# A four-layer kernel on eight cores: the grams of a state-space scan as one rounded pass each, with their operands stacked through DRAM, and six dummy multiplies moved behind four transposes

## The chip, the cores and the metric

One Trainium2 chip, all eight NeuronCores of it (two dies of four cores). Each core works on its own copy of the program: core c takes image c // 2 of four, the odd cores with the image turned end for end, and writes one half of that image's tokens. The cores do not speak to each other. The metric is the device time of one launch, in microseconds, of the slowest core; the median of several launches is compared.

## The reference, cut to what matters

Four residual layers on x of shape (4, 96, 32, 32). Layer 0 is a pooled bilinear convolution, layers 2 and 3 are linear attention and a feed-forward part in a narrow format. The change is in layer 1, whose inner part is a selective scan in four directions over 1024 tokens:

```python
xs = jnp.stack([xf, xf[..., ::-1], xt, xt[..., ::-1]], axis=1)
dbc = jnp.einsum('bkcl,krc->bkrl', xs, x_proj_w)
dlt, b, c = (dbc[:, :, :R], dbc[:, :, R:R + N], dbc[:, :, R + N:])        # R = 6, N = 16
dlt = jax.nn.softplus(einsum(dlt, dt_proj_w) + dt_proj_b)
dA = dlt[..., None] * A_log[None, :, :, None, :]
phi = jnp.exp(-jnp.cumsum(dA, axis=3))
dbx = dlt[..., None] * jnp.swapaxes(b, 2, 3)[:, :, None] * xs[..., None]
h = phi * jnp.cumsum(dbx / (phi + 1e-12), axis=3)
y = jnp.einsum('bkdln,bknl->bkdl', h, c) + Ds[None, :, :, None]
```

With these inputs the decay is so small that the kernel's test picks a branch in which phi is taken as one. Then y(l) = sum over m <= l of (C(l) . B(m)) v(m), with v = dlt * x: a product of a 128 by 128 gram (C . B), a triangular mask and v within a chunk of 128 tokens, plus a state carried between chunks.

## The kernel before, in words

The engines' programs are written out by hand, one block for each of SyncE (`sp`), TensorE (`pe`), ScalarE (`act`), VectorE (`dve`) and GpSimd (`pool`), with named semaphores (`ev[...]`) between them; there is no scheduler. What stands in an engine's block runs in that order.

Layer 1 goes through these stages:

- `layer1_in`: in-projection and a depthwise convolution; then the x-projection (L652, L653) leaves B and the time-step rows of all four directions in `pa` and the C rows in `pb`. The rows of one direction are 32 partitions apart: 16 of B (or C), 6 of the time step, one of ones. ScalarE and VectorE copy them to SBUF: `T_b` (L1062, L1442) and two zero-padded copies of C, `T_c[0]` with the first two directions in partitions 0 to 63 (L1455) and `T_c[1]` with the last two in partitions 64 to 127 (L1457). GpSimd clears both with two memsets (L1823) ahead of that.
- 16 turns (`TURNS`, L659 to L682): transposes (L676) and the time-step product (L681) on TensorE, exp on ScalarE (L1078), `VT` = v on VectorE (L1418). In turns 4 and 9 ScalarE also makes `T_bp[b]`, a copy of `T_b` in which every second block of 32 partitions is zeroed by a mask (L1069).
- The chain of states `HS` over the chunks (L698 to L715), with small products of 32 columns of weights (L713) in turn with those of the gate (L693). After it TensorE reads the flag that picks the branch (L937 to L942).
- `flat_scan`: for each of the eight chunks c, TensorE makes the gram of chunk c + 1 (L728: for b in 0, 1 one fp32 product of `T_bp[b]` with both `T_c` side by side, 128 x 256), VectorE multiplies the four 128 x 128 blocks by the masks into `GM` (L1482), and TensorE applies them: six products into `px` (L752, L753, four of them with 128 columns of moving data and 128 columns of weights or 64) and three of 192 columns into `pa` or `pb` (L759, L760, L761). L753 and L760 are the products with the carried state; they contract over all 128 partitions of `HS` and of the padded `T_c`. An fp32 product stands in the trace as two records, a rounded-format one (`float32r`) as one.
- Then the transposed half is added (L767, L768), the branch ends, VectorE takes statistics (L1503), ScalarE and VectorE normalize the first four chunks (`first_rows` L1146, `row_norm` L1527), TensorE transposes them back (`from_rows`, L811 and L812), and `layer1_out` goes on: `columns` on ScalarE (L1153), the gate on VectorE (`gated`, L1592), the first product of the next convolution (`first`, L819 and L820). Where TensorE has nothing to do, `keep_warm(n)` (L513) issues n bf16 products of 512 columns on a tile of zeros, which nobody reads; they are L516 in the trace. There are six ahead of `from_rows` (L944) and three behind it (L823).

SyncE's queue issues nothing between the load of the last weights (L473) and the store of the result (L433).

## Time and profile before

| | us |
|---|---|
| median of three runs (lowest, highest) | 270.7 (269.29, 270.93) |
| the profiled execution, its time | 270.39 |
| its span, first to last instruction, on the slowest core (6) | 268.6 |
| spans of the eight cores | 267.3 to 268.6 |
| busy on core 6: TensorE / VectorE / ScalarE / GpSimd | 247.4 / 175.0 / 84.9 / 47.6 |

The profile gives engine by engine what was busy and what ended each idle stretch, and it follows the chain of work that ended last back through the program. PE is TensorE's multiply, PEld its weight load, DVE VectorE, ACT ScalarE, POOL GpSimd, SPq SyncE's queue. Each row of a timeline gives start (us), length (us), engine, line, operation, output<-inputs, shapes, count, and in brackets the idle time before it with what ended it. On a TensorE row the first shape is that of the weights, rows * columns, and the second is the moving data. The TensorE records overlap since their ends are modelled; the starts are what to read. The granted clock is 0.98 of full speed on all cores in the mean.

### The profile page before, as it was taken

The page shows a single profiled execution, that of the slowest core. Times are in us where ns is not written, and L with a number is a line of the kernel's source. Part 1 is how long each engine was busy: PE and PEld are TensorE (multiplying, and loading weights), DVE is VectorE, ACT ScalarE, POOL GpSimd, SP SyncE. Part 2 cuts the span into 40 slices and gives each one's busy share as a digit, 9 for nine tenths or more (in the row PEclk, how much of TensorE's full clock was granted, in tenths as well). Part 3 has the DMA queues.
Part 4 walks back from the last instruction along what each step waited for, and adds up shares of the span by engine and source line. Part 5 has one row for each costly group of instructions (what it writes and reads, how often), then busy time and mean ns, then how long its engine had stood idle before and what let it go on. Part 6 is the DMA issues. An engine that isn't in the chain of part 4 may idle for free.

```text
span 268.6 us, 2835 instructions; the slowest of 8 cores (267.3 to 268.6 us)
## 1 busy us (share of the span) xinstructions
PE 247.4 (92%) x994; PEld 133.1 (50%) x1000; DVE 175.0 (65%) x380; ACT 84.9 (32%) x186; POOL 47.6 (18%) x36
## 2 busy tenths in 40 slices
PE   6779999999999999998999999979999999788782
PEld 2344444444433434455645898866444358336530
DVE  4959957676663559759743434156899747778654
ACT  4333000000003059648735111133674522172112
POOL 5045085780000207500000000000028000000000
PEclk9999999999999999999999999999999999979979
DMA  6986999968680000000000000000000000000001
GB/s 162 263 222 196 249 295 335 309 202 252 174 239 4 0 1 0 0 0 2 0 1 0 2 0 2 2 6 2 0 0 4 0 0 0 0 2 0 1 0 29
DMA packets 5187, 19.88 MB, mean 74 GB/s; under 512 B 848, under 2 KB 1200, under 8 KB 4784
## 3 DMA queue, kind: packets, MB, share of 16 engines
q1 hardware_dynamic: 4944, 19.40, 25.2%
q10 hardware_dynamic: 224, 0.25, 0.3%
q8 instruction: 9, 0.15, 0.2%
q14 instruction: 10, 0.08, 0.1%
HBM read 17.88 MB, written 0.98 MB: 70 GB/s over the span
## 4 chain that ended last, share of the span: by engine, by line
PE 79%; DVE 10%; ACT 3%; DMA 2%; issue 2%; SPq 0%; DVEq 0%; ACTq 0%
PE px L570 23%; PE px L618 9%; PE px L681 4%; PE px L752 3%; PE pc L728 3%; PE pb L713 2%; PE pa L841 2%; PE pc L676 2%; DMA stack<-p_low 2%; PE px L753 1%; PE pa L693 1%; PE pa L516 1%; PE pa L550 1%; PE pb L516 1%; PE px L693 1%
## 5 line engine op out<-in xcount | busy, mean ns | idle before, releaser
L570 PE MATMUL px<-ring,wsym 128*96 128x512 f32 x144 | 64.4, 592 | 0.0
L570 PEld LDWEIGHTS px<-ring,wsym 128*96 128x96 f32 x144 | 23.4, 163 | 32.1 <-issue 28.5
L1391 DVE TENSOR_TENSOR ring<-rep,ring 128x1024 f32<-128x1024 f32 x12 | 15.9, 1329 | 8.0 <-DMA ring<-pool_dram 8.0
L1029 ACT ACTIVATE arena<-pack 128x128 f32<-128x128 f32 x6 | 1.9, 388 | 58.0 <-DMA bkv<-b_kv_dram 58.0
L1411 DVE SCALAR_TENSOR_TENSOR pa<-arena,pack,pa 128x480 f32<-128x480 f32 (+2 forms) x21 | 18.5, 882 | 0.7
L1482 DVE TENSOR_TENSOR ring<-pc,pack 128x512 f32<-128x512 f32 x8 | 5.5, 691 | 14.4 <-PE pc L728 14.4
L516 PE MATMUL pc<-idle 128*128 128x512 bf16 x45 | 12.9, 424 | 1.4 <-POOL idle L1800 1.3
L618 PE MATMUL px<-arena,ring 128*128 128x512 f32 x32 | 13.9, 592 | 0.0
L1391 DVE TENSOR_TENSOR ring<-rep,pc 128x1024 f32<-128x1024 f32 x9 | 10.9, 1217 | 4.0 <-PE px L570 3.5
L1809 POOL TENSOR_TENSOR arena<-arena 128x480 f32<-128x480 f32 (+2 forms) x6 | 8.0, 1341 | 29.3 <-DMA arena<-pairs_dram 17.8
L681 PE MATMUL px<-pack,arena 128*128 128x384 f32 x32 | 13.1, 490 | 0.0
L1838 POOL MEMSET arena<- 128x204 f32 x2 | 0.6, 320 | 66.2 <-PE pb L768 66.1
L1391 DVE TENSOR_TENSOR ring<-rep,pb 128x1024 f32<-128x1024 f32 x8 | 9.5, 1210 | 3.6 <-PE pb L550 2.0
L1845 POOL TENSOR_TENSOR arena<-arena 128x1024 f32<-128x1024 f32 x3 | 7.1, 2365 | 19.9 <-ACT arena L1184 19.7
L618 PE MATMUL px<-arena 128*128 128x512 f32 x24 | 10.6, 596 | 0.0
L752 PE MATMUL px<-ring,arena 128*128 128x128 f32 (+1 forms) x64 | 10.2, 281 | 0.0
L1418 DVE TENSOR_TENSOR arena<-arena 128x384 f32<-128x384 f32 x16 | 8.6, 555 | 2.1 <-ACT arena L1078 1.9
L1814 POOL TENSOR_TENSOR wsym<-wsym,arena 128x480 f32<-128x480 f32 (+2 forms) x5 | 9.7, 1949 | 0.7
L618 PEld LDWEIGHTS px<-arena,ring 128*128 128x128 f32 x32 | 6.1, 189 | 7.7 <-issue 7.7
L1107 ACT ACTIVATE arena<-px 128x256 f32<-128x256 f32 x4 | 2.4, 612 | 23.0 <-PE px L753 23.0
L1472 DVE COPY arena<-pb 16x192 f32<-16x192 f32 x14 | 5.0, 359 | 6.9 <-PE pb L713 6.9
L1391 DVE TENSOR_TENSOR ring<-rep,pa 128x1024 f32<-128x1024 f32 x6 | 7.2, 1219 | 3.3 <-PE px L570 3.3
(312 smaller groups left out, 485.2 us busy)
## 6 DMA issues: line engine op xcount, KB each, us to landing
ring<-pool_dram SPq DMA_DIRECT2D x12, 512.0 KB, 6.9
pack<-pack_dram SPq DMA_DIRECT2D x6, 527.5 KB, 7.0
arena<-pairs_dram SPq DMA_DIRECT2D x3, 960.0 KB, 11.0
arena<-pairs_dram SPq DMA_DIRECT2D x2, 1152.0 KB, 13.2
arena<-pairs_dram SPq DMA_DIRECT2D x1, 1344.0 KB, 16.0
pool_dram<-pooled SPq DMA_DIRECT2D x6, 128.0 KB, 2.7
arena<-pairs_dram SPq DMA_DIRECT2D x1, 576.0 KB, 8.3
stack<-p_high SPq DMA_DIRECT2D x3, 128.0 KB, 3.4
```

The source lines that it names most:

```text
L516: mm(bank, idle[:, 0:128], idle[:, :], start=True, stop=True)
L570: return mm(px[0:C, h * HL:(h + 1) * HL], wsym[0:n, t * C:(t + 1) * C], slot(t, n)[:, h * HL:(h + 1) * HL], start=(t == 0), stop=(t == NPA ...
L618: last = mm(img(px[:, :])[:, 16 * h:16 * h + 16, :], diag[:, n * 128:(n + 1) * 128], pad[:, dy + 16 * h:dy + 16 * h + 16, dx:dx + HW], sta ...
L681: mm(q, chunk(T_b, i % NCH), W["w_dt"][:, 2 * E * turn:2 * E * (turn + 1)], start=True, stop=True) \
L728: last = mm(pc[:, o:o + 2 * CH], chunk(T_bp[b], c), T_cc[:, :, c * CH:(c + 1) * CH], start=True, stop=True)
L752: mm(dst, VT[:, NCH + c, b, e], g[:, b, 1, :], start=(b == 0), stop=False)
L1391: v.tensor_tensor(slot(n), row(rep, block), second, mul).then_inc(ev["pair_pp"], 1)
L1411: own(v.scalar_tensor_tensor(out, src, weight(t), out, mul, add))
L1418: v.tensor_tensor(VT[:, i, :, :], DLT[:, i % 4, :, :], both, mul).then_inc(ev["d_v"], 1)
L1809: g.tensor_tensor(part[2], part[2], part[3], ALU.mult).then_inc(ev["pair_wt"], 1)
L1814: g.tensor_tensor(w_pair, w_pair, part[2], ALU.add).then_inc(ev["wsym_late"], 1)
L1845: g.tensor_tensor(c2_acc[2], c2_acc[2], c2_prod[t % 2], ALU.add).then_inc(ev["tap_add"], 1)
```

## The change

B and C are no longer held as whole fp32 operands for the gram. ScalarE rounds `T_b` and later the single, unpadded `T_c` to the high parts (in turns 3 and 9, in place of the masked copies), GpSimd subtracts to get the low parts, and SyncE writes all four to a DRAM tensor and reads them back restacked: `B_stacks` holds for each direction high and low of each of the 16 rows, twice; `C_stacks` holds the high part twice, then the low part twice, so that a contraction over 64 partitions gives all four partial products. The other half of the partitions is cleared by GpSimd. Each gram is then one `float32r` pass of 128 x 256 in place of an fp32 product. TensorE waits for the eight loads (`bc_in`, 128) ahead of the branch. The two products with the carried state contract over 64 partitions (`HS[64:128]` with `T_c[64:128]`, `HS[0:64]` with `T_c[0:64]`), since `T_c` has no zeros any more. The memsets cover 64 partitions x 2048 in place of 128 x 1024. The six dummies move from ahead of `from_rows` into `layer1_out`, behind it, in place of the three there. The chains of semaphores of one engine are merged (`own_a`, `own_b`, `own_c` to one or two).

```diff
-        T_cc = ring[:, 0:2 * L].rearrange("p (t l) -> p t l", t=2)
-        T_c = [ring[:, 0:L], ring[:, L:2 * L]]
-        T_bp = [ring[:, 2 * L:3 * L], ring[:, 3 * L:4 * L]]
+        T_c = ring[:, L:2 * L]
+        B_split = [rows(5), rows(17.5)]
+        C_split = [rows(23), ring[:, 0:L]]
+        B_stack = [B_stacks[:, b * L:(b + 1) * L] for b in range(2)]
+        C_stack = C_stacks[:, :].rearrange("p (b t l) -> p b t l", b=2, t=2)
...
+            def split_out(i, ready, count):
+                sp.wait_ge(ev[ready], count)
+                if i < 2:
+                    sp.dma_start(split_dram[0, :, i, :], B_split[i]).then_inc(ev["bc_out"], 16)
+                else:
+                    twice = C_split[i - 2].rearrange("p (v l) -> p v l", v=1).broadcast_to([128, 2, L])
+                    sp.dma_start(split_dram[i - 1], twice).then_inc(ev["bc_out"], 16)
+
+            def stacks_in(first):
+                def source(first, d):
+                    return bass.AP(tensor=split_dram.tensor, offset=(128 * first + Q * d) * 2 * L, ap=[[256 * L * first, 2], [L, 2 * N], [1, L]])
+
+                sp.wait_ge(ev["bc_out"], 32 * (first + 1))
+                for t in range(2):
+                    for b in range(2):
+                        dst = C_stack[:, b, t, :] if first else B_stack[b]
+                        sp.dma_start(dst[64 * t:64 * t + 64, :].bitcast(F32), source(first, 2 * t + b)).then_inc(ev["bc_in"], 16)
...
+            for first in range(2):
+                split_out(2 * first, "bc_hi", first + 1)
+                split_out(2 * first + 1, "bc_lo", first + 1)
+                stacks_in(first)
             store()
...
-                        last = mm(pc[:, o:o + 2 * CH], chunk(T_bp[b], c), T_cc[:, :, c * CH:(c + 1) * CH], start=True, stop=True)
+                        last = mm(pc[:, o:o + 2 * CH], chunk(B_stack[b], c), C_stack[:, b, :, c * CH:(c + 1) * CH],
+                                  start=True, stop=True)
...
-                        last = mm(dst, HS[:, c, e], chunk(T_c[1], c), start=False, stop=True)
+                        last = mm(dst, HS[64:128, c, e], chunk(T_c, c)[64:128, :], start=False, stop=True)
...
-                    mm(y, chunk(T_c[0], c), HS[:, c, :], start=False, stop=False, skip_group_check=True)
+                    mm(y, chunk(T_c, c)[0:64, :], HS[0:64, c, :], start=False, stop=False, skip_group_check=True)
...
-                keep_warm(3, pa[:, HL:L])
+                keep_warm(6, pa[:, HL:L])
...
                 pe.wait_ge(ev["flag"], 2)
+                pe.wait_ge(ev["bc_in"], 128)
...
                 pe.wait_ge(ev["z_sb"], 4)
-                keep_warm(6, px[:, HL:L])
                 from_rows(range(0, 2), 0)
...
-                    if i in (4, 9):
+                    if i in (3, 9):
...
-                        b = i // 8
-                        fn(T_bp[b], T_b, ACT.Copy, scale=KC["k_mark"][:, 2 + b:3 + b]).then_inc(ev["tb_nat"], 1)
+                        if i == 9:
+                            act.wait_ge(ev["tc_sb"], 2)
+                        fn((B_split, C_split)[i // 8][0].bitcast(F32R), (T_b, T_c)[i // 8], ACT.Copy).then_inc(ev["bc_hi"], 1)
...
+            for i, (whole, (high, low)) in enumerate(((T_b, B_split), (T_c, C_split))):
+                pool.wait_ge(ev["bc_hi"], i + 1)
+                g.tensor_tensor(low.bitcast(F32R), whole, high, ALU.subtract).then_inc(ev["bc_lo"], 1)
```

TensorE, the third chunk of `flat_scan` before: the gram of chunk 3, then the products of chunk 2 (a name is the output's buffer, then the inputs'; the shape is the output's; `w_gm` says that a masked gram is there, `z_sb` that a PSUM bank is free).

```order
L728 MATMUL pc<-ring 128x256 [waits w_gm]
L728 MATMUL pc<-ring 128x256
L752 MATMUL px<-ring,arena 128x128 [waits z_sb,w_gm]
L752 MATMUL px<-ring,arena 128x128
L753 MATMUL px<-ring,arena 128x128
L752 MATMUL px<-ring,arena 64x128 x2
L753 MATMUL px<-ring,arena 64x128
L759 MATMUL pa<-arena,ring 128x192 [waits z_sb]
L760 MATMUL pa<-arena,ring 128x192
L761 MATMUL pa<-arena,ring 128x192
```

And the same place now.

```order
L759 MATMUL pc<-C_stacks,B_stacks 128x256 [waits w_gm]
L759 MATMUL pc<-C_stacks,B_stacks 128x256
L783 MATMUL px<-ring,arena 128x128 [waits z_sb,w_gm]
L783 MATMUL px<-ring,arena 128x128
L784 MATMUL px<-ring,arena 128x128
L783 MATMUL px<-ring,arena 64x128 x2
L784 MATMUL px<-ring,arena 64x128
L790 MATMUL pa<-arena,ring 128x192 [waits z_sb]
L791 MATMUL pa<-arena,ring 128x192
L792 MATMUL pa<-arena,ring 128x192
```

Nothing moved; only the operands differ. The output's shape does not show the rows of the weights: in the built program the array is set to 128 rows by 128 columns for all of these before but L752 and L753 with 64 columns (128 by 64). Now L784 is 64 rows by 128 columns and, with 64 columns, 64 by 64; L791 is 64 by 128.

TensorE behind the branch, before, from its end to the first product of the convolution (`lm_na`, `lm_n` count normalized chunks, `lm_u` gated pieces).

```order
L941 UNCONDITIONAL_BRANCH
L516 MATMUL px<-idle 128x512 [waits z_sb]
L516 MATMUL px<-idle 128x512 x5
L811 MATMUL pc<-pack,arena 128x128 [waits lm_na,z_sb]
L812 MATMUL px<-pack,arena 64x128
L811 MATMUL pc<-pack,arena 128x128 [waits lm_na]
L812 MATMUL px<-pack,arena 64x128
L811 MATMUL pc<-pack,arena 128x128 [waits lm_n,z_sb]
L812 MATMUL px<-pack,arena 64x128
L811 MATMUL pc<-pack,arena 128x128 [waits lm_n]
L812 MATMUL px<-pack,arena 64x128
L516 MATMUL pa<-idle 128x512 x3
```

And now, from the first transpose on.

```order
L842 MATMUL pc<-pack,arena 128x128 [waits lm_na,z_sb]
L843 MATMUL px<-pack,arena 64x128
L842 MATMUL pc<-pack,arena 128x128 [waits lm_na]
L843 MATMUL px<-pack,arena 64x128
L842 MATMUL pc<-pack,arena 128x128 [waits lm_n,z_sb]
L843 MATMUL px<-pack,arena 64x128
L842 MATMUL pc<-pack,arena 128x128 [waits lm_n]
L843 MATMUL px<-pack,arena 64x128
L547 MATMUL pa<-idle 128x512 x6
L850 MATMUL pa<-arena,pack 128x256 [waits lm_u]
```

The transposes now come first and the dummies after them; there are six dummies in all here where there were nine.

SyncE's queue, now, from the last load of weights to the store of the result; before, L440's store came right behind the load of `bkv`.

```order
L480 DMA bkv<-b_kv_dram 128x192 x2
L486 DMA split_dram<-arena 128x1024 [waits bc_hi]
L486 DMA split_dram<-arena 128x1024 [waits bc_lo]
L500 DMA B_stacks<-split_dram 64x1x1024 [waits bc_out]
L500 DMA B_stacks<-split_dram 64x1x1024 x3
L489 DMA split_dram<-arena 256x1x1024 [waits bc_hi]
L489 DMA split_dram<-ring 256x1x1024 [waits bc_lo]
L500 DMA C_stacks<-split_dram 64x1x1024 [waits bc_out]
L500 DMA C_stacks<-split_dram 64x1x1024 x3
L440 DMA out_dram<-xb 96x512 [waits fo]
```

Twelve DMAs are new. The stores of C stand behind the loads of B, and the loads of C behind everything.

## Rows read from the trace of the kernel before

**Rows 1.** The page, part 4: the chain that ended last, by engine.

```profile
PE 79%; DVE 10%; ACT 3%; DMA 2%; issue 2%; SPq 0%; DVEq 0%; ACTq 0%
```

**Rows 2.** The same chain in order of time, scan only: start us, us, what.

```profile
149.28 0.63 PE px L752 x4
...
152.11 0.86 PE pc L728 x4
...
155.61 0.86 PE pc L728 x4
...
175.76 0.45 PE pa L767 x2
```

**Rows 3.** Timeline of TensorE in the third chunk, single starts.

```profile
156.87 0.28 PE L753 MATMUL px<-ring,arena 128*128 128x128 f32 x1
157.23 0.49 PE L752 MATMUL px<-ring,arena 128*64 128x128 f32 x3
...
157.67 0.27 PE L753 MATMUL px<-ring,arena 128*64 128x128 f32 x1
...
158.14 0.33 PE L759 MATMUL pa<-arena,ring 128*128 128x192 f32 x1
```

**Rows 4.** Timeline of TensorE where weights of four rows follow weights of 96.

```profile
90.36 0.40 PE L626 MATMUL pc<-pack 96*96 96x288 f32 x1
...
90.96 0.32 PE L627 MATMUL pc<-pack 4*128 4x192 f32 x1
```

**Rows 5.** The chain again: rounded-format products of layer 0, 512 columns each.

```profile
45.29 0.47 PE pa L550 x2
```

**Rows 6.** Source view of L550: its weight loads, ns min/median/max.

```profile
L550 PEld LDWEIGHTS pa<-stack,one_hot x12: 186/190/193, 20.9 to 73.7; 96*128 96x128 f32 x12
```

**Rows 7.** Timeline at the start of the scan.

```profile
147.29 1.99 PE L728 MATMUL pc<-ring 128*128 128x256 f32 x8
...
148.46 0.69 DVE L1482 TENSOR_TENSOR ring<-pc,pack 128x512 f32<-128x512 f32 x1 [1.47 <-PE pc L728]
```

**Rows 8.** Timeline from the end of the branch to the next convolution.

```profile
180.30 0.91 ACT L1146 ACTIVATE arena<-pa,stats 128x192 f32<-128x192 f32 x2 [0.82 <-DVE stats L1522]
...
181.19 0.98 PEld L516 LDWEIGHTS px<-idle 128*128 128x128 bf16 x6 [1.81 <-issue]
...
182.49 0.27 PE L811 MATMUL pc<-pack,arena 128*128 128x128 f32 x1
...
183.37 0.81 PE L516 MATMUL pa<-idle 128*128 128x512 bf16 x3
...
184.71 0.70 PE L819 MATMUL pa<-arena,pack 128*128 128x256 f32 x2 [0.53 <-DVE ring L1592]
```

**Rows 9.** Timeline: SyncE's issues, GpSimd's two-input operations, ScalarE's masked copies.

```profile
26.96 1.84 SPq L457 DMA_DIRECT2D rep<-pool_dram  x3
...
36.42 2.19 POOL L1814 TENSOR_TENSOR wsym<-wsym,arena 128x480 f32<-128x480 f32 x1
...
101.83 4.86 POOL L1830 TENSOR_TENSOR arena<-arena 128x1024 f32<-128x1024 f32 x2 [8.33 <-ACT arena L1047]
...
120.67 1.14 ACT L1069 ACTIVATE ring<-arena,pack 128x1024 f32<-128x1024 f32 x1
...
125.99 1.14 ACT L1069 ACTIVATE ring<-arena,pack 128x1024 f32<-128x1024 f32 x1
```

**Rows 10.** The DMA view: issues, count, KB each, us from issue to landing.

```profile
x<-x_dram SPq DMA_DIRECT2D x1, 192.0 KB, 3.1
...
out_dram<-xb SPq DMA_DIRECT2D x1, 192.0 KB, 2.1
```

**Rows 11.** Windows while weights load; last three numbers: granted clock, DMA share, GB/s.

```profile
66.00:68.00 2.00, 2.00 (x7) 0.78 (x5) 1.44 (x2) 0.00 (x0) 0.00 (x0) 1.00 1.03 364
72.00:76.00 4.00, 4.00 (x12) 1.78 (x11) 2.11 (x2) 0.00 (x0) 0.00 (x0) 1.00 0.95 224
76.00:80.00 4.00, 4.00 (x11) 1.51 (x10) 2.77 (x3) 0.00 (x0) 0.00 (x0) 1.00 0.86 275
```

More of the change, by code:

```diff
@@ L190 @@
     *"pair_mm".split(),
-    *"pad_zero inproj in_copied in_first tap tap_add conv_diag conv conv_pe xi0 xi1 x_wh".split(),
+    *"pad_zero inproj in_copied in_first tap tap_add conv_diag conv conv_pe xi0 xi1 x_wh bc_hi bc_lo bc_out bc_in".split(),
     *"proj tb_nat tb_wh tc_sb d_tr d_xb d_xv d_mm d_ex d_v".split(),
@@ L200 @@
     *"w_g w_gm w_y w_o w_r y_tr".split(),
-    *"s_mm s_abs s_x s_exp s_u s_dv s_sel s_bc s_act s_step s_acc s_ys s_own".split(),
+    *"s_mm s_abs s_x s_exp s_u s_dv s_sel s_bc s_act s_step s_acc s_own".split(),
     *"lm_st lm_ve lm_rs lm_off lm_na lm_n lm_tr lm_e lm_u".split(),
@@ L213 @@
     *"b_tr b_rs b_r b_n b_na b_back b_xn b_xna up up16 up_r up8 dn dn16 fo".split(),
-    *"dve_a dve_b dve_c act_a act_b act_c".split(),
+    *"dve_a dve_b act_a".split(),
 ]
@@ L260, in four_layers @@
         x0 = sb("x0", [C, L])
+        with ExitStack() as under:
+            C_stacks = under.enter_context(nc.sbuf_tensor("C_stacks", [128, 4 * L], F32R))
+            under.enter_context(nc.sbuf_tensor("pooled_and_T_c", [128, 3 * L], F32))
+            B_stacks = under.enter_context(nc.sbuf_tensor("B_stacks", [128, 2 * L], F32R))
         rep = sb("rep", [128, 4 * L])
@@ L786, in full_scan @@
                         pe.wait_ge(ev["s_sel"], at + 1)
-                        for p, t in ((pa, T_b), (pb, T_c[d // 2])):
+                        for p, t in ((pa, T_b), (pb, T_c)):
                             for h, cs in halves:
@@ L966, in _ @@
             fn = nc.scalar.activation
-            own_a = Chain(act, ev["act_a"])
-            own = Chain(act, ev["act_b"])
-            own_c = Chain(act, ev["act_c"])
+            own = Chain(act, ev["act_a"])
             def group_norm(g, own):
@@ L980, in token_scale @@
                 act.wait_ge(ev["a_ve"], 2 * k + "ab".index(g) + 1)
-                own_c(fn(ln_rs, ln_var, ACT.Ln))
+                own(fn(ln_rs, ln_var, ACT.Ln))
                 fn(ln_rs, ln_rs, ACT.Exp, scale=-0.5).then_inc(ev[g + "_rs"], 1)
@@ L1001, in layer0 @@
                 fn(spots(HOT_ROWS, 8), whole(pair, 8), ACT.Copy).then_inc(ev["one_hot"], 1)
-                group_norm("g0", own_a)
+                group_norm("g0", own)
                 act.wait_ge(ev["pool_rows"], 1)
@@ L1254, in layer1 @@
                     full_scan()
-                first_rows(own_a)
+                first_rows(own)
                 layer1_out()
@@ L1316, in token_statistics @@
                 n = 4 * len(which)
-                own_c(last)
+                own(last)
                 for c in range(n):
                     last = v.bn_aggr(out=mv[:, c, :], in_=st[:, 6 * c:6 * c + 6])
-                own_c(last)
+                own(last)
                 v.tensor_scalar(ln_var, mv[:, :, 1], LN_EPS, None, add).then_inc(ev[done], 1)
@@ L1643, in attention @@
                 dve.wait_ge(ev["a_rs"], k + 1)
-                refine(own_c).then_inc(ev["a_r"], 1)
+                refine(own).then_inc(ev["a_r"], 1)
                 dve.wait_ge(ev["a_r"], k + 1)
@@ L1678, in feed_forward @@
                 dve.wait_ge(ev["b_rs"], k + 1)
-                own_c(refine(own_c))
+                own(refine(own))
                 v.scalar_tensor_tensor(ln_off, mv[:, :, 0], -1.0, ln_rs, mul, mul).then_inc(ev["b_r"], 1)
@@ L1821, in _ @@
             pool.wait_ge(ev["g_sum"], 2)
-            for t in T_c:
-                g.memset(t, 0.0).then_inc(ev["x_wh"], 1)
+            for t in range(2):
+                g.memset(C_stack[64 * t:64 * t + 64, :, 1 - t, :].bitcast(F32), 0.0).then_inc(ev["x_wh"], 1)
+            pool.wait_ge(ev["x_wh"], 2)
             for t in range(1, POOL_TAPS_1):
@@ L1866, in build @@
     pooled = nc.dram_tensor("pool_dram", (3, 2 * Q, L), F32, kind="Internal").ap()
+    parts = nc.dram_tensor("split_dram", (3, 128, 2, L), F32, kind="Internal").ap()
     packed = nc.dram_tensor("pack_dram", (128, NPACK), F32, kind="ExternalInput").ap()
-    four_layers(nc, x, out, pooled, packed, w, k)
+    four_layers(nc, x, out, pooled, parts, packed, w, k)
 def constants():
```

14 lines of the change are left out of this document (5 added, 9 removed).

## The prediction

> **What bounds the kernel now.** I read the page's chain first, then that chain in order of time, then timelines of the places the change touches, then windows and the DMA view. The chain is TensorE for 79% of the span [rows 1], and through the scan it is nothing else: a gram of 0.86 us closes each chunk, and chunks follow each other at 155.61 - 152.11 = 3.50 us [rows 2]. So what TensorE saves or spends in a chunk counts in full, eight times. In front of the scan TensorE is bound by the chain of states, behind it by an exchange with VectorE and ScalarE. All sums are made against the profiled execution, 270.39 us (span 268.6, 1.8 around it); the median of the runs is 270.7, 0.3 more.
>
> **The grams.** A rounded product of 512 columns takes 0.47 / 2 = 0.235 us in the chain [rows 5], so one of 256 takes some 0.11 and a gram's two 0.22, in place of 0.86: 0.64 less. Its weight load lasts 0.19 us [rows 6]; if none of it hid, the two would take 2 x (0.19 + 0.11) = 0.60, 0.26 less. I take 0.64, since the 128-column products of the scan stream 0.11 each (four from 157.23 to 157.67 [rows 3]) behind a load apiece. Six grams (chunks 2 to 7) save 6 x 0.64 = 3.8. The first two do not save all: TensorE reaches the first at 147.29, VectorE's mask of it starts 148.46 and ends 149.15 [rows 7], and the first masked product starts at 149.28 [rows 2]. With the gram 0.65 shorter, the mask is done 0.65 sooner and TensorE waits for it: 0.6 saved, the second gram behind cover. Together -4.4 us, with bounds -5.1 (all eight in full) and -2.2 (0.26 for six, 0.6).
>
> **The 64-row products.** Here the change costs. In the third chunk TensorE goes from weights of 128 columns to weights of 64 and back. The last record before the first switch starts 156.87, and the second one after it 157.23: two intervals of 0.11 would be 0.22, and they took 0.36, so 0.14 went into the switch. Back at 128 columns: 157.67 to 158.14 is 0.47, where 0.11 and one record of 192 columns (0.16) make 0.27: 0.20 [rows 3]. Both, 0.34, are just what 3.50 has over the sum of the streams. Rows switch as well as columns: L626 (96 rows, 288 columns, 0.24) starts 90.36 and L627 with 4 rows has its second record at 90.96, where 90.36 + 0.24 + 0.16 = 90.76: 0.20 lost, with no wait between them [rows 4]. Before, each chunk has two switches. Now the weights go 128x128, 64x128 (state into px), 128x64, 64x64 (state again), 128x128, 64x128 (state into y), 128x128: six switches, by these prices 0.20 + 0.14 + 0.14 + 0.20 + 0.20 + 0.20 = 1.08, against 0.34. That is 0.74 more for each chunk and 8 x 0.74 = +5.9 us. Fewer rows bring nothing back: a product takes its columns' time. Bounds: 0, if 64-row weights load ahead like the others, and 8 x 4 x 0.30 = +9.6, if each added switch costs half as much again.
>
> The rows show that TensorE pauses 0.14 to 0.20 us where the array's split changes [rows 3, 4]. The Trainium skill, TensorEngine Tiling (Array Packing), section Key Properties, says that changing the tiling mode, not just the tile, drains TensorE; the trace agrees for two kinds of change, and no row here has 64-row tiles. By that rule the sum is the one given; without it the change would be 5.9 us faster.
>
> **The dummies.** Behind the branch TensorE does nothing for 1.8 us that nothing but its own issue explains, until 181.19; then come six dummies in 1.30 us, and only at 182.49 the first transpose [rows 8], though ScalarE's first two chunks were done at 180.30 + 0.91 = 181.21. Without the dummies the transposes start some 0.1 after 181.19: -1.2. The idle stretch stays, since it is not the dummies'. What hides them now is the wait for the gate: they take 1.30 from 183.37 - 1.2, to 183.47, and the product behind them is due at 184.71 - 1.2 = 183.51 [rows 8], with 0.04 to spare. The chain behind shifts as a whole. Bounds: -1.3 and 0 (if another idle takes the place).
>
> **The stacks.** Twelve DMAs are new, on a queue that had none here, and TensorE waits for the last ahead of the branch. Behind that wait stands the whole scan, and VectorE and ScalarE wait for it in turn. The wait costs only what lies beyond 147.29 [rows 7]. I follow it. The first rounding is one turn earlier than 120.67, about 119.8, and takes 1.14: 120.9. GpSimd subtracts in 4.86 / 2 = 2.4 us, or in 1024 / 480 x 2.19 = 4.7 as beside VectorE in layer 0 [rows 9]. A store of 192 KB lands in 2.1 us, a load in 3.1 [rows 10]; at 275 GB/s 0.7 of each is bytes [rows 11], so 1.4 and 2.4 are fixed, about 0.5 of either behind the last byte. An issue takes 1.84 / 3 = 0.61 [rows 9]. With 275 GB/s and 3.2 us of GpSimd: low part of B at 124.1, stored at 127.4 (1.4 + 1.9), four loads issued till 129.8, then the two stores of C, which have long been ready (125.99 + 1.14 + 3.2 = 130.3 for the low one). Loads and stores are 3.1 MB in a row from 129.3, 11.5 us: 140.8, complete 141.3. The last four loads: first byte 143.2, 1.05 MB in 3.8, complete 147.5. That is 0.2 late. With 364 GB/s and 2.4 us it is 143 (nothing late), with 224 GB/s and 4.7 us 153 (5.6 late) [rows 11]. I take +0.3, near the middle one.
>
> **Small terms, at nothing.** The two ScalarE passes stay 1.14 long; the one at turn 3 sits where the one at turn 4 sat, under TensorE's stream. GpSimd's memsets double to about 3.7 us, but its next work comes 10 us later (start 101.83 [rows 9]). If the subtractions slowed VectorE's turns by a tenth, that would be up to 1 us; it is in the range.
>
> **Sum.** 270.39 - 4.4 + 5.9 - 1.2 + 0.3 = 271.0 us: no change that can be seen. About 1% is what a measurement of this kernel tells from none, so faster means below 268.0 and slower above 273.4.
>
> **Rivals.** (A) The row switches are free. TensorE queues weight loads and may load 64-row weights while the product before runs; then 5.9 goes and the time is 265.1. For it: 64 rows are no other column split, and only one place in the trace shows a row switch. Against it: that place shows the full 0.20 [rows 4]. The Trainium skill, TensorE: Matmul & The Clock Gate, section The mechanism (Part 3), says that a weight load whose row group does not conflict, or that goes to the background buffer, is pulled ahead of running multiplies; by that the switch would cost nothing. (B) The stacks land late, on the other side: SyncE issues in order, and the stores of C stand behind the loads of B. At 224 GB/s with a slow subtraction TensorE stands 5.6 us at 147.29, and the time is 271.0 + 5.3 = 276.3. It decides from 2.7 us of wait on. For it: all eight cores do this at once, and the 224 was measured under such load [rows 11]. Against it: the queue is empty otherwise, and half of the pieces would have to be slow. (C) The rounded weights don't hide: -2.2 in place of -4.4, 273.2. Against it: other loads of 0.19 us hide. That the dummies bring nothing (272.2) lies in the forecast's own range, 269.3 to 272.7.
>
> **How the numbers follow.** Forecast 0.54, A 0.22, B 0.15, C 0.09. Faster is A and a little of the forecast's edge with cheap switches: 0.25. Slower is B and some of C beyond 273.4: 0.19. Within 1%: 0.56. The range has to take in A's centre and reach above C into the early part of B: 264.8 to 274.2. It leaves most of B (0.12) and the far half of A's spread (0.07) out.
>
> **What would show it.** Right: the grams' records stand 0.11 us apart, the period of a chunk is 3.50 - 0.64 + 0.74 = 3.6 us, with an idle stretch of the weight loader ahead of each L784 and L791 and of the products behind them; the last loads of the stacks land between 143 and 149; the transposes L842 start right at the end of the idle stretch behind the branch. A period of 2.9 makes A right. An idle stretch of TensorE ahead of the first L759, released by a DMA of `C_stacks`, of over 1 us makes B right. A gram over 0.4 us makes C right. If the wait for `lm_u` starts later than the dummies' end, my cover for them is wrong.

## The result: slower by 21%

Over 4 runs the changed kernel takes 328.86 us (327.39 to 329.12); the kernel before took 270.49 us beside it (269.29 to 270.93). The ratio is 1.2144, 95% interval 1.2057 to 1.2231. The forecast was 271.0 us with a range of 264.8 to 274.2: the time lies 55 us above it. The profiled execution took 327.39 us, with a span of 325.1 on the slowest core (6). In some executions of any of these kernels some cores show a lower granted clock and end later; the ratios leave such executions out, but not here and in experiment 3, where half of them or more are of that kind.

The profile after. From its page, parts 2 and 4 (40 slices of 8.1 us; the chain that ended last, by engine), against [rows 1]:

```profile
PE   6999999999999996992000999999989999978873
...
PEclk9999999999999999997555555555599999999959
DMA  7879999674000012351111000000000000000000
...
PE 59%; DVE 14%; DMA 13%; SPq 4%; ACT 3%; issue 2%; POOL 1%; DVEq 0%; ACTq 0%
```

DMA, with its queue on SyncE, has gone from 2% to 17% of the chain. TensorE shows three empty slices with a DMA share of one tenth beside them, and ten slices at half the granted clock, seven of them with TensorE busy again. The chain in order of time from the first subtraction to the scan, on the slowest core (start us, us, what), stands where [rows 7] had TensorE walk straight from the states into its grams:

```profile
119.82 2.36 POOL arena L1866
...
122.20 2.83 DMA split_dram<-arena
...
130.52 5.22 SPq L489
...
135.79 18.42 DMA split_dram<-ring
...
155.87 22.21 DMA C_stacks<-split_dram
178.08 1.15 issue
179.24 0.80 PE pc L759 x2
```

SyncE's queue in the same stretch (timeline: start, us, what is issued), to be held against the 0.61 us an issue of [rows 9] and the 2.1 to 3.1 us to landing of [rows 10]:

```profile
119.77 2.76 SPq L486 DMA_DIRECT2D split_dram<-arena  x2
125.05 5.42 SPq L500 DMA_DIRECT2D B_stacks<-split_dram  x4
130.52 5.22 SPq L489 DMA_DIRECT2D split_dram<-arena  x1
135.79 2.31 SPq L489 DMA_DIRECT2D split_dram<-ring  x1
154.22 5.27 SPq L500 DMA_DIRECT2D C_stacks<-split_dram  x4
```

The store of C's low part, issued at 135.79, landed at 154.20, and the last load of 256 KB took 22.21 us. Windows of the same core, against [rows 11] (last three numbers: granted clock, DMA share, GB/s):

```profile
127.00:135.00 8.00, 7.57 (x38) 4.69 (x38) 7.50 (x13) 5.29 (x18) 2.48 (x1) 1.00 0.12 42
137.00:141.00 4.00, 4.00 (x30) 1.73 (x29) 1.75 (x5) 1.56 (x5) 0.00 (x0) 1.00 1.02 400
...
157.00:177.00 20.00, 0.00 (x0) 0.00 (x0) 0.00 (x0) 0.00 (x0) 0.00 (x0) 0.50 0.13 50
...
151.00:179.00 28.00, 0.00 (x0) 0.00 (x0) 0.00 (x0) 0.00 (x0) 0.00 (x0) 0.50 0.11 42
179.00:232.00 53.00, 52.41 (x161) 36.25 (x162) 9.26 (x35) 4.11 (x8) 0.00 (x0) 0.50 0.00 1
```

This is the reading that finds the cause. While only loads of stacks run (157 to 177) the share of the 16 DMA engines is 0.13 = 2/16, at 50 GB/s. The stores of C run at 1.02 and 400 GB/s for four microseconds (137 to 141). It is no lack of bandwidth. The share is a mean over the 16 engines; 0.13 reads as two that work without a pause and fourteen with nothing to do, and experiments 1 and 2 test that. Each load has a source of [2 repeats, 32 rows, L], so its slowest step has 2 elements. The stores of C spread over all 16 engines, but by this reading their pieces on the two engines queue behind the loads of B, and a store is done when its last piece is; so the store of 18.42 us is the loads' doing too. An estimate from these windows agrees: 1 MB of B at 50 GB/s from 125.7 on is 21 us, and two sixteenths of the stores' 2 MB another 5, which gives 152 for a store that landed at 154.2. In experiment 1, whose loads use all engines, the same store lands in 8.8 us on core 2. The Trainium skill, DMA: Bandwidth & Descriptors, section Why a DMA increments its semaphore by 16 and not by 1, says that the number of engines of a DMA is the largest up to 16 that divides the slowest dimension (of more than one element) of both access patterns; the trace agrees, 0.12 to 0.13 beside 2/16.

The second loss is in the last two rows. Behind the empty 28 us the granted clock is 0.50 (the 1.2 GHz level), and on this core it stays there through 53 us in which TensorE is busy for 52.41. In the scan a chunk takes nearly twice as long (timeline of TensorE, two starts of the same product one chunk apart, 6.48 us, against 3.50 in [rows 2] and 3.60 at full clock in experiment 1):

```profile
193.92 0.41 PE L783 MATMUL px<-ring,arena 128*128 128x128 f32 x1
...
200.40 0.42 PE L783 MATMUL px<-ring,arena 128*128 128x128 f32 x1
```

How long the half clock lasts differs from core to core. All eight cores have their first gram between 177.7 and 181.7, but the clock is back at 1.00 at about 198 on core 4, 204 on cores 0 and 7, 215 to 218 on cores 1, 2 and 3, 234 on core 5 and 235 on core 6, and the spans go from 309.0 (core 4) to 325.1 us (core 6). The metric takes the last of them. Windows of core 4:

```profile
179.00:197.00 18.00, 16.23 (x51) 11.53 (x52) 4.36 (x16) 1.02 (x2) 0.00 (x0) 0.50 0.00 1
199.00:232.00 33.00, 31.11 (x177) 22.76 (x176) 16.50 (x59) 10.30 (x21) 0.65 (x2) 1.00 0.01 3
```

A third, small one is in the turns. Timeline of GpSimd's two subtractions and of VectorE beside them:

```profile
119.82 2.35 POOL L1866 TENSOR_TENSOR arena<-arena 128x1024 fp32r<-128x1024 f32 x1 [7.32 <-ACT arena L1099]
127.59 2.48 POOL L1866 TENSOR_TENSOR ring<-ring,arena 128x1024 fp32r<-128x1024 f32 x1 [5.41 <-ACT arena L1099]
```

```profile
119.93 3.13 DVE L1447 TENSOR_TENSOR arena<-arena 128x384 f32<-128x384 f32 x2
...
123.32 1.01 DVE L1447 TENSOR_TENSOR arena<-arena 128x384 f32<-128x384 f32 x2
...
128.10 2.86 DVE L1447 TENSOR_TENSOR arena<-arena 128x384 f32<-128x384 f32 x2
```

Two of VectorE's products take 1.01 us, and 3.13 and 2.86 where a subtraction runs: about 2 us of waiting each time. The source view of these products (ns, min/median/max) and those of TensorE's transposes in the turns, before and now:

```profile
L1447 DVE TENSOR_TENSOR arena<-arena x16: 539/555/2661, 117.1 to 135.2; 128x384 f32<-128x384 f32 x16
L676 PE MATMUL pc<-pack,arena x48: 270/271/329, 116.1 to 132.3; 128*128 128x128 f32 x48
L707 PE MATMUL pc<-pack,arena x48: 270/271/330, 115.1 to 133.6; 128*128 128x128 f32 x48
```

From the first transpose to the last are 16.25 us before and 18.5 now, on every one of the eight cores: the turns are 2.2 us longer.

Behind the branch, against [rows 8]:

```profile
237.97 0.91 ACT L1176 ACTIVATE arena<-pa,stats 128x192 f32<-128x192 f32 x2 [0.82 <-DVE stats L1550]
...
238.66 0.30 PE L842 MATMUL pc<-pack,arena 128*128 128x128 f32 x1 [1.49 <-ACT arena L1176]
...
239.87 1.24 PE L547 MATMUL pa<-idle 128*128 128x512 bf16 x5
...
240.99 0.70 PE L850 MATMUL pa<-arena,pack 128*128 128x256 f32 x2
```

From ScalarE's first chunk to the first product behind it are 240.99 - 237.97 = 3.02 us, where there were 184.71 - 180.30 = 4.41. The granted clock is 1.00 here on all eight cores; experiment 5 shows what happens where it is not.

### The profile page after: what moved, and what is told of

It reads as the page before. It is cut to its first block, busy times and chain, and to the rows that moved or that the text cites. A ratio compares the mean times of both kernels' runs of the same rounds, so it can differ in the third digit from the quotient of the medians.

```text
span 325.1 us, 2812 instructions; the slowest of 8 cores (309.0 to 325.1 us)
## 1 busy us (share of the span) xinstructions
PE 273.4 (84%) x975; PEld 146.0 (45%) x981; DVE 178.9 (55%) x380; ACT 84.9 (26%) x186; POOL 54.1 (17%) x38
## 4 chain that ended last, share of the span: by engine, by line
PE 59%; DVE 14%; DMA 13%; SPq 4%; ACT 3%; issue 2%; POOL 1%; DVEq 0%; ACTq 0%
PE px L601 20%; DMA C_stacks<-split_dram 7%; DMA split_dram<-ring 6%; PE px L783 5%; DVE pa L1440 4%; PE px L784 3%; PE px L649 3%; SPq L500 2%; SPq L489 2%; DVE pb L1440 2%; PE pb L790 1%; PE pa L790 1%; PE pb L791 1%; PE pa L791 1%; PE pb L792 1%
## 5 line engine op out<-in xcount | busy, mean ns | idle before, releaser
L759 PE MATMUL pc<-C_stacks,B_stacks 128*128 128x256 f32 x16 | 6.5, 520 | 30.6 <-issue 30.6
L1440 DVE SCALAR_TENSOR_TENSOR pa<-arena,pack,pa 128x480 f32<-128x480 f32 (+2 forms) x21 | 18.5, 883 | 0.7
L759 PEld LDWEIGHTS pc<-C_stacks,B_stacks 128*128 128x128 f32 x16 | 4.9, 333 | 30.9 <-issue 30.9
L783 PE MATMUL px<-ring,arena 128*128 128x128 f32 (+1 forms) x64 | 17.5, 430 | 0.4 <-DVE ring L1510 0.4
L547 PE MATMUL pc<-idle 128*128 128x512 bf16 x45 | 14.3, 461 | 1.4 <-POOL idle L1827 1.3
L783 PEld LDWEIGHTS px<-ring,arena 128*128 128x128 f32 (+1 forms) x64 | 13.5, 274 | 2.4 <-issue 1.8
L1447 DVE TENSOR_TENSOR arena<-arena 128x384 f32<-128x384 f32 x16 | 12.4, 797 | 1.0 <-ACT arena L1108 1.0
L784 PE MATMUL px<-ring,arena 64*128 64x128 f32 (+1 forms) x32 | 11.8, 472 | 0.0
L707 PE MATMUL pc<-pack,arena 128*128 128x128 f32 x48 | 8.1, 276 | 2.8 <-DVE arena L1477 2.8
```

Of the source, the lines that this page charges most:

```text
L547: mm(bank, idle[:, 0:128], idle[:, :], start=True, stop=True)
L707: last = pe.transpose(p[:, o:o + 128], x, KC["k_id"][:, :])
L759: last = mm(pc[:, o:o + 2 * CH], chunk(B_stack[b], c), C_stack[:, b, :, c * CH:(c + 1) * CH], start=True, stop=True)
L783: mm(dst, VT[:, NCH + c, b, e], g[:, b, 1, :], start=(b == 0), stop=False)
L784: last = mm(dst, HS[64:128, c, e], chunk(T_c, c)[64:128, :], start=False, stop=True)
L1440: own(v.scalar_tensor_tensor(out, src, weight(t), out, mul, add))
```

## The experiments

Twelve kernels ran, the last chosen after the others. The kernel before was timed beside each on the same chip, with a median between 270.4 and 270.8 us.

**1. Each load in two pieces of 32 rows.** Theory: the loads run on 2 engines because of the 2 at the head of the source. Rivals: too many bytes, or too slow a queue.

```diff
-    return bass.AP(..., ap=[[256 * L * first, 2], [L, 2 * N], [1, L]])
+    return bass.AP(..., offset=... + 256 * L * first * v, ap=[[L, 2 * N], [1, L]])
...
-    sp.dma_start(dst[64 * t:64 * t + 64, :]..., source(first, 2 * t + b))
+    for v in range(2):
+        at = 64 * t + 32 * v
+        sp.dma_start(dst[at:at + 32, :]..., source(first, 2 * t + b, v))
```

> The changed kernel, with each of the eight stack loads cut into two DMAs of 32 rows whose slowest dimension is 32, where it was 2; same bytes, same order, 16 issues for 8. Theory 1 (a load whose slowest dimension is 2 runs on 2 of 16 DMA engines: 51 to 53 GB/s, share 0.13): the loads' windows show a share near 1, the last stack is there before TensorE is (148.6), no idle stretch, no half clock; time 270.4 + 2.4 (VectorE held by GpSimd's subtractions in the turns) - 4.4 + 5.9 - 1.3 = 273, 271 to 276. Rival 1 (the bytes of eight cores into and out of DRAM are slow as such, or reading what was just written is): the loads stay near 50 GB/s and the time stays over 310. Rival 2 (SyncE's queue: issues that take 3.6 to 5.2 us): with twice the issues the stacks come later still, over 330.

Measured: 275.52 us over all five executions, ratio 1.0164 (1.0117 to 1.0211), that is +4.4 us. 53 us are back with the same bytes and twice the issues. Windows of core 2 (its columns as above), where the stores of C and the loads of C run:

```profile
133.00:137.00 4.00, 4.00 (x23) 1.93 (x21) 2.64 (x8) 1.76 (x7) 0.00 (x0) 1.00 1.02 403
141.00:143.00 2.00, 2.00 (x17) 0.92 (x14) 0.74 (x3) 0.67 (x3) 0.00 (x0) 1.00 0.97 256
```

The loads now have a share of 0.97, and the clock is 1.00 in both windows. The bytes and the queue are out. What is left is the number of engines, or the number of DMAs in flight, which experiment 2 parts. The time is in the expected range (271 to 276), above its centre of 273. The profiled execution took 285.64 us, since its core 5 is late: its TensorE waits 1.07 us ahead of the first gram and then goes at a granted clock of 0.50 from 152 to 179, and it ends at 283.5; the other seven end at 269.8 to 271.9.

**2. As many and as small loads, slowest step of 2 kept.** The rows of a stack are only taken in another order, the same for B and C.

```diff
+    offset=... + N * L * u, ap=[[256 * L * first, 2], [L, N], [1, L]]
...
+    for u in range(2): at = 64 * t + 32 * u
```

> The changed kernel with 16 stack loads of 32 rows and 128 KB, as many and as large as in e1_loads_32, but each with a slowest step of 2 elements in its source (2 x 16 rows). It tells the shape of the source from the number and size of the DMAs. Theory (a load whose slowest step has 2 elements runs on 2 of the 16 DMA engines): as slow as the changed kernel, first gram about 179, 325 to 333 us, DMA share 0.13 while the loads run. Rival (more and smaller DMAs were what helped e1_loads_32): 275.5.

Measured: 326.79 us (325.66 to 329.71). Window of core 2 while only loads run, and its first gram at 178.9:

```profile
158.00:176.00 18.00, 0.00 (x0) 0.00 (x0) 0.00 (x0) 0.00 (x0) 0.00 (x0) 0.50 0.13 52
```

Sixteen loads of 128 KB in both kernels, 51 us between them: it is the shape of the source, since number, size and bytes are the same. The rival falls.

**3. The wait filled with dummy products.** 145 dummies ahead of TensorE's wait keep it busy; the stacks are as late as in the changed kernel.

```diff
+    keep_warm(145)
     pe.wait_ge(ev["bc_in"], 128)
```

> The changed kernel, with 145 more dummy products (0.213 us each at full clock, 31 us) ahead of TensorE's wait for the stacks; loads as slow as they were. Theory (the 31 us idle stretch took the granted clock to half, and the scan paid for it): the clock stays at full, a chunk takes some 3.6 us in place of 6.47, the stacks land at the same 178, and the time is 328.9 less 8 x 2.87 = 23 and less some 3 us around it: 302, 299 to 306. Rival (the half clock has another cause, such as the load of the scan itself): over 320.

Measured: median 313.01 us (306.27 to 323.28), ratio 1.158 (1.1509 to 1.1652), above the 299 to 306 that were expected; the profiled execution took 306.27. Its windows on the slowest core (4):

```profile
149.00:180.00 31.00, 31.00 (x145) 13.99 (x144) 0.00 (x0) 1.07 (x2) 0.00 (x0) 1.00 0.12 45
181.00:230.00 49.00, 45.91 (x241) 32.40 (x242) 23.26 (x79) 12.16 (x24) 0.65 (x2) 0.97 0.01 2
```

The loads are as slow as before (45 GB/s), the clock stays at 1.00 through the wait, and the first gram starts at 181.5. From there to the end of the span are 304.1 - 181.5 = 122.6 us, where the changed kernel needs 325.1 - 179.24 = 145.9. So the half clock cost 23.3 us of the profiled execution, on the core where it lasted longest; on core 4 of the changed kernel the same stretch is 128.6 us, so there it cost 6. By the medians the kernels are only 328.86 - 313.01 = 15.9 apart. The profile was of the fastest of four executions. In each of the other three a single core ended at 309.0 to 321.1 us with a granted clock of 0.93 to 0.97, and the other seven at 300.6 to 304.6, as in the profiled one. Why that core's clock was lower is open: these executions left no trace.

**4. The 64-row products alone, in the kernel before.**

```diff
-    last = mm(dst, HS[:, c, e], chunk(T_c[1], c), ...)
+    last = mm(dst, HS[64:128, c, e], chunk(T_c[1], c)[64:128, :], ...)
...
-    mm(y, chunk(T_c[0], c), HS[:, c, :], ...)
+    mm(y, chunk(T_c[0], c)[0:64, :], HS[0:64, c, :], ...)
```

> The kernel before, with only the two products with the carried state cut to 64 rows (its padded C has zeros in the others). Theory (each change of the array's row split costs 0.14 to 0.20 us): a chunk of the scan takes 3.50 + 0.74 = 4.24 us, the time is 270.4 + 5.9 = 276.3 (275 to 277.5). Rival (64-row weights load ahead, switches free): 3.50 and 270.4.

Measured: 276.68 us, ratio 1.0231 (1.0202 to 1.0259), that is +5.9 us. The chain in order of time, two grams a chunk apart:

```profile
152.34 0.86 PE pc L728 x4
...
156.56 0.86 PE pc L728 x4
```

4.22 us, in place of 3.50: 0.72 for four added switches. The term of the prediction (0.74 a chunk, 5.9 in all) stands, and rival A, that they are free, falls.

**5. The dummies alone, in the kernel before.**

```diff
-    keep_warm(3, pa[:, HL:L])
+    keep_warm(6, pa[:, HL:L])
     pe.wait_ge(ev["lm_u"], 1)
...
-    keep_warm(6, px[:, HL:L])
```

> The kernel before, with only the six dummies moved behind the four transposes in place of the three there. Theory: the first transpose follows the end of the idle stretch behind the branch at once, 1.2 to 1.3 us earlier, all behind it shifts: 269.2. Rival (the wait for the gate only moves, dummies end too late): 270.4.

Measured: 269.66 us, ratio 0.9964 (0.9945 to 0.9983), that is -1.0 with an interval of -0.5 to -1.5, about as expected. But the cores of the profile differ. Timeline of TensorE on core 2, then on core 7, the slowest: the dummies and the product behind them.

```profile
181.15 1.46 PE L516 MATMUL pa<-idle 128*128 128x512 bf16 x6
182.49 0.70 PE L819 MATMUL pa<-arena,pack 128*128 128x256 f32 x2
```

```profile
181.75 2.77 PE L516 MATMUL pa<-idle 128*128 128x512 bf16 x6
184.31 0.67 PE L819 MATMUL pa<-arena,pack 128*128 128x256 f32 x2
```

On core 7 the granted clock is 0.51 from 181.0 to 184.5, the six dummies take twice their time, and the product starts at 184.31 though the gate's first piece was ready at 182.69. From the first transpose to that product are 3.80 us there and 3.32 on core 6, 2.24 to 2.37 on the other six. Such a drop is not new: it stands on one core of eight in the kernel before (0) and in experiment 4 (1), with about 1.5 us lost. Over all profiles with the dummies behind the transposes it stands on 21 of 96 cores, and in eight of the twelve the slowest core is one of them. Whether their new place makes it more frequent is open.

**6. All products 128 rows again, on experiment 1.** The states are kept twice, each copy zero in the other's rows.

```diff
+    HS = [rows(16, 1.5) as before, rows(23, 1.5)]
...
-    mm(dst, HS[64:128, c, e], chunk(T_c, c)[64:128, :], ...)
+    mm(dst, HS[1][:, c, e], chunk(T_c, c), ...)
...
-    mm(y, chunk(T_c, c)[0:64, :], HS[0:64, c, :], ...)
+    mm(y, chunk(T_c, c), HS[0][:, c, :], ...)
```

> The kernel of e1_loads_32 with the states kept in two copies, each zero in the other's 64 rows, so that all products of the scan have 128 rows again; two memsets of 64 x 1536 more on GpSimd and one copy of 1.74 us more on VectorE ahead of the turns. Theory (four added switches cost 0.74 us a chunk, in this kernel too): 275.5 - 5.9 = 269.6 us (268.8 to 270.6; up to 0.4 of the copy may show), period of a chunk some 2.9 us. Rival: with the short grams another engine is late in the scan (VectorE's masks or ScalarE's), and the period doesn't fall below 3.3: 272.5.

Measured: 269.44 us, ratio 0.9955 (0.9931 to 0.9979): by the ratios 5.7 us less than experiment 1. Chain:

```profile
157.59 0.23 PE pc L761 x2
...
160.47 0.23 PE pc L761 x2
```

A chunk takes 2.88 us. The second copy of the states costs more than the 0.4 us that it was given: the turns start at 115.4 to 117.1 on the eight cores, 116.3 in the mean, in the changed kernel at 114.7 to 116.2, 115.4 in the mean. The slowest core of the profile (7, 268.6 us against 264.6 to 266.2) is again the one whose dummies run at half clock.

**7. The same with plain grams.** It prices the rounded format in place.

```diff
-    chunk(B_stack[b], c), C_stack[:, b, :, ...]
+    chunk(B_stack[b], c).bitcast(F32), C_stack[:, b, :, ...].bitcast(F32)
```

> The kernel of e6_full_rows with the stacks read in plain f32 by the grams (four passes for each product, as before the change); the loads are cut in 32-row pieces and the state products have 128 rows, as there. Against e6_full_rows this prices the gram term by itself. Prediction's theory: 6 x 0.64 + 0.6 = 4.4 us more than e6_full_rows, that is 269.6 + 4.4 = 274.0 us (273.0 to 274.8). Rival (rounded weight loads don't hide, 0.60 for a gram in place of 0.22): only 2.2 more, 271.8.

Measured: 274.03 us, 4.6 more than experiment 6. Chain:

```profile
157.83 0.86 PE pc L761 x4
...
161.34 0.86 PE pc L761 x4
```

3.51 against 2.88 is 0.63 a chunk (0.86 - 0.23); the prediction had 0.64 and 4.4 in all. The weight loads hide, and rival C falls.

**8 to 11. Where the subtractions stand, and what the transfers do.** Four kernels on the ground of experiment 6 try to win back the turns' time. In the first two each stack comes in one load of 64 rows, whose slowest step has 32 or 64 elements, and the parts of C are stored with their rows interleaved. Experiment 8 has B's low part from VectorE and C's from GpSimd after the turns, experiment 9 both from VectorE, C's at turn 11. Of experiment 8:

```diff
+    if i == 5:
+        dve.wait_ge(ev["bc_hi"], 1)
+        v.tensor_tensor(B_split[1], T_b, B_split[0], sub).then_inc(ev["bc_lo"], 1)
```

> The kernel of e6_full_rows with each stack load in one DMA over 64 rows whose slowest step has 32 or 64 elements, and GpSimd no longer subtracting beside the turns: the low part of B on VectorE at turn 5, that of C on GpSimd behind the last turn. Theory (a GpSimd subtraction holds a VectorE product for its whole length, 2.1 us each time, of which some 1.2 comes back to the path each time; VectorE has 4 us of waits in the turns for a subtraction of 1.2): 269.6 - 2.2 = 267.4 us (266.6 to 268.4); the last stack lands about 145. Rival 1 (the slower turns of after come from elsewhere, such as the DMAs): 269.6. Rival 2 (the later subtraction makes the stacks of C late): the first gram waits for a DMA past 147.5, 269 to 271.

> As e7_split_subtract, with both subtractions on VectorE, at turns 5 and 11. Theory (VectorE is busy 14.0 of 18.4 us of the turns, so 2 x 1.2 us fit into its waits): 267.4 us (266.6 to 268.4). Rival (TensorE, ScalarE and VectorE take turns so closely that VectorE's added time goes into the path in full): 269.0 to 269.8, nothing won against e6_full_rows.

Measured: 275.73 (ratio 1.0161, 1.0132 to 1.0190) and 276.03 us (1.0191, 1.0166 to 1.0216). Both expectations are missed by 8 us. The turns did shrink: TensorE's transposes run from 116.8 to 133.6 in experiment 9, from 117.1 to 135.6 in experiment 6. But the stacks came late. In experiment 9, SyncE issued the store of C's low part at 132.11 and the loads of C at 144.45, so the store took some 12 us; the first gram starts at 149.0 to 153.5, by core, and at 153.3 to 155.2 in experiment 8. Behind these waits of 1.4 to 7.2 us the granted clock is 0.50 for a stretch of the scan on all cores but core 2 of experiment 9, which waits 1.89 us; on core 7 of experiment 9 it is 0.50 from 152 to 158, and its scan takes 26.0 us against 24.0 in experiment 6. Rival 2 of experiment 8 is what happened, at a higher price than it was given.

Experiments 10 and 11 store C once, 512 KB a part in place of 1 MB, with loads of 32 rows; 10 subtracts on VectorE, 11 on GpSimd, and nothing else differs between the two.

```diff
-    twice = C_split[i - 2]....broadcast_to([128, 2, L])
-    sp.dma_start(split_dram[i - 1], twice)
+    sp.dma_start(split_dram[i // 2, :, i % 2, :], (B_split, C_split)[i // 2][i % 2])
...
+    steps = [[2 * L, N], [0, 2]] if first else [[L, 2 * N]]
```

> The kernel of e6_full_rows with the parts of C stored once (512 KB each in place of 1 MB; the load repeats them), loads of 32 rows, and both subtractions on VectorE at turns 5 and 11. In e7_split_subtract and e8_vector_subtract the turns' products took 16.9 us from first to last in place of e6_full_rows' 18.5, but the stores of C held the loads up till 143 to 145.5. Theory (those stores' bytes and their interleaved rows were the delay, the turns' gain is real): stores of C done by 136, last stack landed by 143, 269.4 - 1.6 = 267.8 us (267.0 to 268.6). Rival (the stacks are late however they are stored, by contention of eight cores): 269.5 or more, with TensorE waiting for a DMA ahead of the first gram.

> As e9_once_vector, with the two subtractions on GpSimd beside the turns as in the changed kernel. It prices the place of the subtractions by itself. Theory: no stack is late in either, so this is as fast as e6_full_rows, 269.4 us (268.6 to 270.2), 1.6 more than e9_once_vector; VectorE's product lasts some 2.6 us twice in the turns. Rival (the transfers beside the turns slow them): with half the bytes of C stored, the turns are shorter here too, and both come to 268.

Measured: 271.95 (1.0053, 1.0023 to 1.0082) and 270.35 us (0.9987, 0.9971 to 1.0003). Half the bytes of C gained nothing: the store of its low part still lands in 7.3 us (7.0 in experiment 6), and eight loads of B stand ahead of it on the queue; experiment 12 changes that. Experiment 10 takes the rival's side, and experiment 11 comes just above its range (268.6 to 270.2). Timeline of TensorE's first gram on the slowest core, and the windows ahead of it and around it:

```profile
151.37 1.21 PE L758 MATMUL pc<-C_stacks,B_stacks 128*128 128x256 f32 x4 [3.41 <-issue]
```

```profile
145.00:150.00 5.00, 2.95 (x21) 1.38 (x20) 1.17 (x4) 2.61 (x7) 0.00 (x0) 1.00 0.38 85
150.00:154.00 4.00, 2.28 (x9) 1.99 (x10) 1.71 (x6) 0.00 (x0) 0.00 (x0) 0.64 0.00 0
```

TensorE has nothing to do from 151.37 - 3.41 = 147.96 on; the DMA engines work for 0.38 of the window from 145 to 150. Behind it the clock is 0.64. The 1.6 us won in the turns made TensorE early, the data was not, and the clock fell as well: experiment 11, with the slower turns (18.5 us against 16.9) and no wait on any core, is 1.6 us faster.

**12. All stores ahead of all loads.** Experiment 10 with another order on SyncE, and VectorE's second subtraction at turn 10 in place of 11; the two are not told apart.

```diff
+    split_out(0, "bc_hi", 1)
+    split_out(1, "bc_lo", 1)
+    sp.wait_ge(ev["bc_out"], 32)
+    split_out(2, "bc_hi", 2)
+    split_out(3, "bc_lo", 2)
     for first in range(2):
-        split_out(2 * first, "bc_hi", first + 1)
-        split_out(2 * first + 1, "bc_lo", first + 1)
         stacks_in(first)
```

> The kernel of e9_once_vector with all four stores issued ahead of the loads of both stacks, and VectorE's second subtraction one turn earlier (10 in place of 11). In e9_once_vector the stores of C (issued at 131.6 and 132.1) stood behind eight loads of B on the DMA engines, the loads of C were issued at 140 to 145, and five cores show TensorE waiting at 147 to 150 and a granted clock of 0.5 to 0.6 behind it. Theory (that order of transfers ate the turns' gain): loads of C issued from 135.5 on, landed by 144, no wait ahead of the first gram at about 147.3, 269.4 - 1.6 = 267.8 us (266.8 to 268.6). Rival (eight cores' transfers together take until 147 or later in any order): 269.5 to 272, the gram again behind a DMA.

Measured: 268.59 us, ratio 0.9909 (0.9883 to 0.9935). SyncE's queue on the slowest core:

```profile
128.94 0.32 SPq L485 DMA_DIRECT2D split_dram<-pooled_and_T_c  x1
131.32 0.32 SPq L485 DMA_DIRECT2D split_dram<-ring  x1
131.68 3.99 SPq L499 DMA_DIRECT2D B_stacks<-split_dram  x8
137.19 5.35 SPq L499 DMA_DIRECT2D C_stacks<-split_dram  x8
```

The loads of C go out 2.8 us earlier than in experiment 10 (137.19 against 140.00), TensorE waits on no core ahead of the first gram, and this is the fastest kernel of the case: 1.8 us (0.9%) under the kernel before beside it, 3.4 us under experiment 10, at the upper end of what was expected. Its two slowest cores, 4 and 5 (266.5 and 267.0 us, the others 263.6 to 265.7), and core 6 have the half clock at the dummies, with 3.8 to 4.0 us from the first transpose to the product; no run tried to win that back.

## Why the prediction was wrong, step by step

**The stacks: the step that failed.** The prediction let the loads have 224 to 364 GB/s, since windows of layer 0 show these [rows 11], with a wait of 0.3 us and at worst 5.6. Those windows are of loads that use all engines. Their bandwidth doesn't carry over to a DMA with another source: the stack loads had 45 to 53 GB/s. TensorE had its last product of states at 147.5, idled from 148.6, and had its first gram at 179.24: a wait of 30.6 us. Experiments 1 and 2 show the shape of the source as the cause. Rival B had the place right (TensorE stands ahead of the branch, behind a DMA of `C_stacks`) and the reason wrong: it argued from contention and the order of the queue, and priced 5.6.

**The clock: a term left out.** Every term of the sum took TensorE's clock as 1.00. A long wait cost more than its length: 23.3 us by the traces of the changed kernel and experiment 3, on the slowest core. Against rival B's arithmetic this is what turns a wait of 30.6 us into a loss of 56. That the loss is so large is partly chance, the metric's: the clock came back 37 us earlier on core 4.

**The account.** In the profiled execution: 327.39 - 271.0 = 56.4 us over the forecast. The first gram is 179.24 - 147.6 = 31.6 late. From it to the end the changed kernel takes 145.9, the forecast 269.2 - 147.6 = 121.6: 24.3. Experiment 3, at full clock through the scan, takes 121.6 to 121.8 there on six of its cores, which is the forecast's figure, and 122.6 and 123.2 on cores 4 and 0, where the dummies met the half clock. So nearly all of the 24.3 is the clock. The 0.5 that remain lie outside the span (327.39 - 325.1 = 2.3, where 1.8 was taken).

**The subtractions: mis-sized.** They stood at nothing, with up to 1 us in the range. VectorE's product is held for the length of a subtraction, 2 us each time, and the turns are 2.2 us longer than before (18.5 against 16.25). Of these, 1.6 go when VectorE does the two (16.9 in experiments 9 and 10, and experiment 11, which differs from 10 in nothing else, has 18.5); the other 0.6 were not parted. On the slowest core only 1.2 us of it show ahead of the scan (last state product 147.5 against 146.3), as its turns happened to start 1.0 earlier than those of core 6 before. The Trainium skill, SBUF — State Buffer, section SBUF: two separate sides, says that VectorE and GpSimd share a port pair that one instruction holds to its end, and that a VectorE operation with two inputs in SBUF takes part in it; the trace agrees: 2661 ns for the held product, 555 for the median.

**The grams: confirmed.** 0.63 a chunk and 4.6 us in all (experiment 7), for 0.64 and 4.4.

**The 64-row products: confirmed.** 0.72 a chunk and 5.9 us in all (experiment 4), for 0.74 and 5.9. In the changed kernel with loads on all engines the chain shows a chunk of 157.20 - 153.60 = 3.60 us, which is the 3.6 that the prediction named. So even with its stacks in time the change would not win: -4.6 + 5.9 - 1.0 + 2.2 for the turns is +2.5 us. Experiment 1 measured +4.4. Of the 1.9 between, its trace shows 0.4 ahead of the turns (their start, in the mean of the eight cores 115.6 against 115.2), and on the two cores that end last but for core 5 (2 and 7, 271.9) the half clock at the dummies, with 3.87 and 3.66 us from the first transpose to the product in place of 2.25. That these make up the rest is a sum of traces, not an experiment.

**The dummies: the size confirmed, the cover only at full clock.** -1.0 by the ratio (experiment 5), 3.02 against 4.41 us in the profile, for -1.2. The prediction gave the cover 0.04 us to spare, at full clock. Where the clock was full it held: in the changed kernel the weight loader is idle for 0.38 us ahead of the product, waiting for the gate. Where the clock fell to half at the transposes (cores 6 and 7 of experiment 5) the dummies end 1.0 to 1.6 us too late. The sum had no term for that.

## What to carry to other kernels

Before pricing a DMA by a bandwidth from the trace, look at the slowest step of its source and its target: the DMA share in a window where it runs alone tells how many engines it uses. When data must arrive by a deadline, give the deadline's distance, and add to a miss what the engine loses behind it; here core 3 of experiment 10 went at 0.64 behind a wait of 3.4 us, and core 5 of experiment 1 at 0.50 for 27 us behind one of 1.07. Dummies that are free at full clock take twice as long at half: give their cover that much room. Making the stage ahead of a deadline faster brings nothing until the transfer's own chain, stores first, is shorter too.

## What the runs showed that I had not expected

- After 30 us without a product the granted clock stayed at 0.50 while TensorE was busy: on core 6 until 235 (52.41 us busy out of the first 53), on core 4 until about 198, with the same program and first grams 1.2 us apart. What decides it is open. After an idle stretch of 3.41 us (experiment 10, core 3) it was 0.64 over the next 4 us.
- A clock that falls once in the wrong place is worth as much as a term of the sum: some 1.0 to 1.7 us at the dummies, on cores that then are often the slowest.
- A store that spreads over all 16 engines can land very late behind transfers that use two of them: 18.42 us for 1 MB, though 400 GB/s were moved over 4 us of it.
- The four added switches cost 0.72 / 4 = 0.18 us each.
- Stores of C with interleaved rows ran at a share of 0.9 to 1.0 but with 245 to 273 GB/s (experiment 9, core 7, 134 to 142), the plain ones of experiment 1 with 403. Why is open.
